# Starting a mixture-of-experts stage on tiles from half of the tokens, and summing its weighted rows in PSUM

**Profiler page.** How to read it: one execution, slowest core, us unless ns; L and a number is a source line. 1 busy time by engine, 2 the same in 40 slices (tenths; PEclk the granted TensorE clock), 3 DMA queues, 4 the chain that set the end, 5 groups by cost and what they waited for, 6 DMA issues and landing times.

```text
span 294.0 us, 5551 instructions
## 1 busy us (share of the span) xinstructions
PE 201.8 (69%) x1223; PEld 152.4 (52%) x1226; DVE 182.0 (62%) x902; ACT 139.1 (47%) x404; POOL 149.6 (51%) x185
## 2 busy tenths in 40 slices
PE   4989998897896533088799999999999970000000
PEld 2567765666554422033588888888888850000000
DVE  1354528879028997925056666766666681399994
ACT  2423335656203303340396777767768610052765
POOL 7000000777775777773037767767767775042330
PEclk9999999996699775559999999999999995555555
DMA  5970000111111111421423343343333110950113
GB/s 174 299 226 12 0 1 2 46 56 56 47 52 44 47 45 56 118 63 47 104 66 94 93 105 92 90 106 89 92 98 86 48 57 12 372 204 1 71 71 143
DMA packets 22372, 25.61 MB, mean 87 GB/s; under 512 B 4388, under 2 KB 16569, under 8 KB 22348
## 3 DMA queue, kind: packets, MB, share of 16 engines
q1 hardware_dynamic: 17958, 16.84, 19.2%
q0 software_dynamic: 4352, 8.50, 8.8%
q10 hardware_dynamic: 38, 0.01, 0.0%
HBM read 14.15 MB, written 11.71 MB: 88 GB/s over the span
## 4 chain that ended last, share of the span: by engine, by line
PE 47%; DVE 24%; POOL 8%; issue 8%; DMA 5%; ACT 5%; SPq 1%; ACTq 0%; POOLq 0%; DVEq 0%
PE bank L720 11%; PE bank L730 10%; POOL y_rows L1437 5%; POOL buckets L1429 4%; DVE by_token L1322 3%; PE bank L447 3%; PE bank L732 3%; PE bank L466 3%; PE bank L448 3%; DVE st L1334 2%; PE bank L707 2%; ACT pay L799 2%; PE bank L539 2%; PE bank L516 2%; DMA by_token<-y_rows 2%
## 5 line engine op out<-in xcount | busy, mean ns | idle before, releaser
L1429 POOL DMA_INDIRECT buckets<-pay,dest x64 | 63.2, 987 | 65.9 <-ACT pay L799 49.1
L1437 POOL DMA_INDIRECT y_rows<-powers_then_yb,row_ids x72 | 70.9, 985 | 41.4 <-DVE powers_then_yb L1287 23.4
L730 PE MATMUL bank<-w_sb,hidden 128*128 x288 | 47.8, 288 | 0.0
L903 ACT ACTIVATE hidden<-bank,bcol 128x128 f32<-128x128 f32 x144 | 41.0, 374 | 7.7 <-PE bank L720 7.6
L720 PE MATMUL bank<-xbT,x_tok 128*128 128x128 f32 x288 | 41.1, 287 | 0.0
L730 PEld LDWEIGHTS bank<-w_sb,hidden 128*128 128x128 f32 x288 | 37.7, 191 | 2.5
L720 PEld LDWEIGHTS bank<-xbT,x_tok 128*128 128x128 f32 x288 | 34.7, 191 | 2.2
L893 ACT ACTIVATE x_tok<-w_sb 128x256 f32 x72 | 26.3, 431 | 0.8 <-issue 0.8
L1287 DVE SCALAR_TENSOR_TENSOR powers_then_yb<-z1T,powers_then_yb,gbc 128x128 f32<-128x128 f32 x72 | 22.3, 350 | 5.7 <-DVE powers_then_yb L1283 0.7
L885 ACT ACTIVATE xbT<-bank 128x512 f32<-128x512 f32 x18 | 10.8, 597 | 29.8 <-PE bank L707 28.7
L942 ACT ACTIVATE by_token<-by_token,scale 128x128 f32<-128x128 f32 (+1 forms) x32 | 9.8, 388 | 29.9 <-DVE scale L1312 29.9
(11 more groups left out here) (169 smaller groups left out, 383.5 us busy)
## 6 DMA issues: line engine op xcount, KB each, us to landing
gates_then_xb<-buckets SPq DMA_DIRECT2D x72, 64.5 KB
by_token<-y_rows SPq DMA_DIRECT2D x8, 520.0 KB, 7.0
x_tok<-in_L_attn_x_dram SPq DMA_DIRECT2D x8, 256.0 KB, 4.8
out_dram<-x1b SPq DMA_DIRECT2D x8, 256.0 KB, 2.5
y_rows<-powers_then_yb,row_ids POOLq DMA_INDIRECT x72, 2.3
w_sb<-in_L_ffn_w_dram SPq DMA_DIRECT2D x1, 1024.0 KB
buckets<-pay,dest POOLq DMA_INDIRECT x64, 2.3
buckets<-pad SPq DMA_DIRECT2D x9, 64.5 KB, 2.6
```

The lines of the kernel that those rows point to most:

```text
L730: mm(ps_o[h][:, i * P:(i + 1) * P], hidden[q % 2][:, s, c, :], w2_sb[:, bass.ds(e * (FC * P) + c * P, P)], start=(c == 0), stop=False)
L903: ins = f(hidden[q % 2][:, s, c, :], ps_hid[(q % 2) * 2 + s // 2][:, at:at + P], ACT.Gelu, bias=bcol[:, bass.ds(e[s] * FC + BIAS_ROW + c, 1)])
L1429: pool.indirect_dma_start(buckets, bass.IndirectOffsetOnAxis(ap=dest[:, k, t:t + 1], axis=0), pay[k][:, t, :], None).then_inc(scattered, 16)
L1437: pool.indirect_dma_start(y_rows, bass.IndirectOffsetOnAxis(ap=row_ids[q][:, s:s + 1], axis=0), yb[q][:, s, :], None, bounds_check=TOKENS ...
```

**Timings so far.**

- median of three runs (lowest to highest): 295.02 us (294.75 to 295.34)
- the profiled execution: 295.8 us, span 294.0 us
- busy share of the span: PE 69%, DVE 62%, POOL 51%, PEld 52%, ACT 47%
- bucket scatters (POOL, 64): 63.2 us busy, first start 51.1 us, last 134.4 us
- row scatters (POOL, 72): 70.9 us busy, first start 151.0 us, last 246.7 us

**Reference program.**

```python
x = _layernorm(x + mixer(x), axis=-1)                 # x1: scan s = s @ A.T + uB_t; y = s @ Cm.T + D
scores = xt @ gate_w
ew, ei = jax.lax.top_k(scores, K)                     # K = 2 of E = 8
ew = jax.nn.softmax(ew, axis=-1)
...
h = jax.nn.gelu(jnp.einsum('td,edf->etf', xt, w1) + b1[:, None, :], approximate=False)
o = jnp.einsum('etf,efd->etd', h, w2) + b2[:, None, :]
y = _layernorm(xt[None, :, :] + o, ln_g[:, None, :], ln_b[:, None, :])
out = jnp.einsum('et,etd->td', wE, y)
...
x = _layernorm(x + ffn(x), axis=-1)
```

**Modification.** The tile list is made in two parts. After the fourth group, a product counts the rows so far, and DVE lists up to 24 full tiles (six batches) of them, in steps placed beside the routing of groups 4 and 5; the rest is listed after group 7. Batches 0 to 5 are loaded after the scatters of groups 0 to 3; the padding is written ahead of batch 4's load, and batch 6 waits for all scatters. `split_b2` moves from behind group 5 to ahead of group 4. PE and ACT take up batch 0 among the work of group 7. The weights of the choices are computed after the last expert batch. At the end, x1, the bias and both weighted rows are added by PE into the eight PSUM banks, by products with the identity; statistics and normalisation read PSUM, and POOL has no sums. The diff, cut to its core:

```diff
+    EARLY = (TOP * TOKENS // HALF // P - (E - 1)) // BT * BT
+    EARLY_BATCHES = EARLY // BT
...
             sp.wait_ge(table_ready, 1)
-            load_batch_of(sp, first_rows, tile_row, 0)
-            sp.wait_ge(pads_in, 16 * (E + 1))
-            scatters_done(sp)
+            scatters_done(sp, 0)
...
             def load_batch(b, q, turn):
-                if later(b, 1):
-                    load_batch_of(sp, first_rows, tile_row, b)
+                if isinstance(b, int) and b == NB:
+                    pad_buckets()
+                if isinstance(b, int) and b == EARLY_BATCHES:
+                    sp.wait_ge(table_ready, 2)
+                    sp.wait_ge(pads_in, 16 * (E + 1))
+                    scatters_done(sp, 1)
+                load_batch_of(sp, first_rows, tile_row, b)
...
             pe.wait_ge(table_ready, 1)
-            pe.wait_ge(x1b_ready, GROUPS)
-
-            scatters_done(pe)
-            pe.wait_ge(b2_steps, 2 * PARTS - 1)
-            for _ in range(IDLE_PRODUCTS):
-                mm(ps_hid[0][:], ident, R[:, 0:TPG, :].rearrange("p l d -> p (l d)"), start=True, stop=True)
+            pe.wait_ge(moe_weights_in, 16 * MOE_LOADS)
             transpose_batch(0, 0, 0)
-            transpose_batch(1, 1, 0)
+            ranks(GROUPS - 1)
             for h in range(BT // 2):
                 up(0, 0, h)
+            count_rows(GROUPS)
+            pe.wait_ge(b2_steps, 2 * PARTS - 1)
+            transpose_batch(1, 1, 0)
             batches(pe, expert_batch)
+
+            pe.wait_ge(wE_ready, 1)
...
+            pe.wait_ge(z_ready, BATCHES * 2)
+            pe.wait_ge(xbT_ready, BATCHES)
...
+            for g in range(GROUPS):
+                h, q = g // QUADS, g % QUADS
+                mm(bank[g][:].rearrange("p (j d) -> p j d", d=P), ident, pay[0][:, tiles_of(g), 0:P], start=True, stop=False)
+                mm(bank[g][:], wET[:, h, :], lnb_sb[:, tiles_of(q), :].rearrange("k j d -> k (j d)"),
+                   start=False, stop=False)
+            for g in range(GROUPS):
+                pe.wait_ge(t0_ready, g + 1)
+                mm(bank[g][:].rearrange("p (j d) -> p j d", d=P), ident, rows_by_token(g * TPG, TPG, 0),
+                   start=False, stop=False)
+                for j in range(TPG):
+                    t = g * TPG + j
+                    pe.wait_ge(t1_ready, t + 1)
+                    ins = mm(bank[g][:, block_of(j)], ident, yin[:, t * TOP + 1, 0:P], start=False, stop=(j == TPG - 1))
+                ins.then_inc(sums_ready, 1)
...
             act.wait_ge(table_ready, 1)
+            act.wait_ge(moe_weights_in, 16 * MOE_LOADS)
             for b in range(2):
                 load_experts(b, b)
-                for h in range(BT // 2):
-                    copy_w1(b, b, h)
+            for h in range(BT // 2):
+                copy_w1(0, 0, h)
+            copy_tokens(GROUPS - 1)
             copy_xbT(0, 0)
-            copy_xbT(1, 1)
+            normalise_x1(GROUPS - 1)
+            second_payload(GROUPS - 1)
...
             make_z1(QUADS)
+            split_b2()
+            first_tiles = early_table()
             for g in range(QUADS, GROUPS):
-                route_group(g)
+                route_group(g, first_tiles)
                 if g == QUADS + 1:
-                    split_b2()
+                    alone(first_tiles)
+            read_counts(2)
+            later_table()
...
-                    ins = stt(row, row, scale[:, bass.ds(t, 1), 1:2].rearrange("p a k -> p (a k)"),
-                              x1b[:, bass.ds(t, 1), :].rearrange("p a d -> p (a d)"), ALU.mult, ALU.add)
-                    if j % TPG == TPG - 1:
-                        ins.then_inc(t1_ready, 1)
+                    row = yin[:, t * TOP + 1, 0:P]
+                    ts(row, row, scale[:, t, 1:2], None, ALU.mult).then_inc(t1_ready, 1)
...
-                    ins = v.bn_stats(st2[:, j, :], yin[:, bass.ds((r * OT + j) * TOP + 1, 1), 0:P]
-                                     .rearrange("p a d -> p (a d)"))
+                    ins = v.bn_stats(st2[:, j, :], bank[r * (OT // TPG) + j // TPG][:, block_of(j % TPG)])
...
-            with pool.Fori(0, GROUPS) as g:
-                pool.wait_ge(t0_ready, g + 1)
-                pool.wait_ge(t1_ready, g + 1)
...
-                gp.tensor_tensor(second_rows, second_rows, first_rows, ALU.add).then_inc(sums_ready, 1)
```

More of the change, by code:

```diff
@@ L206, in mixer_moe_kernel @@
         wET = sb("wET", [P, HALF, P])
-        x1b = sb("x1b", [P, GROUPS * TPG, P])
-        cnt = sb("cnt", [1, 4, E])
+        out_rows = sb("out_rows", [P, GROUPS * TPG, P])
+        cnt = sb("cnt", [1, 8, E])
+        early_upto = sb("early_upto", [1, E + 1])
+        early_tiles = sb("early_tiles", [1, E + 1])
+        early_rows = sb("early_rows", [1, 1])
         cnt_i = sb("cnt_i", [1, E], I32)
@@ L278, in mixer_moe_kernel @@
         wET_ready = sem("wET_ready")
-        bias_product = sem("bias_product")
-        x1b_ready = sem("x1b_ready")
-        scattered = sem("scattered")
+        scattered = [sem(f"scattered{h}") for h in range(HALF)]
         counts_ready = sem("counts_ready")
+        counts_read = sem("counts_read")
         table_steps = sem("table_steps")
@@ L335, in batches @@
         def batches(engine, one):
-            for b in range(NB):
-                one(b, b, 0)
-            with engine.Fori(1, LOOPED) as i:
+            for b in range(2 * NB):
+                one(b, b % NB, b // NB)
+            with engine.Fori(2, LOOPED) as i:
                 for q in range(NB):
@@ L381, in _, with pad_buckets @@
             sp.dma_start(buckets[PAD_TILE:PAD_TILE + P, :], pad[:]).then_inc(pads_in, 16)
-            sp.wait_ge(pad_rows_ready, 1)
+            first_rows = registers(sp, "first_row")
             ends_of = registers(sp, "bucket_end")
[L384 to L388, removed]
-            sp.wait_ge(table_ready, 1)
-            load_batch_of(sp, first_rows, tile_row, 0)
-            sp.wait_ge(pads_in, 16 * (E + 1))
-            scatters_done(sp)
-            def load_batch(b, q, turn):
-                if later(b, 1):
-                    load_batch_of(sp, first_rows, tile_row, b)
+            sp.wait_ge(table_ready, 1)
+            scatters_done(sp, 0)
+            def pad_buckets():
+                sp.wait_ge(pad_rows_ready, 1)
+                for e0 in range(0, E, BT):
+                    sp.load(ends_of, pad_row[0:1, e0:e0 + BT])
+                    for r in values(sp, ends_of, E * CAP - P):
+                        sp.dma_start(buckets[bass.ds(r, P), :], pad[:]).then_inc(pads_in, 16)
+            def load_batch(b, q, turn):
+                if isinstance(b, int) and b == NB:
[5 more added lines that the diff above has]
+                load_batch_of(sp, first_rows, tile_row, b)
                 rows_at = values(sp, first_rows, PAD_TILE)
@@ L553, in ranks, with count_rows @@
                    start=False, stop=True).then_inc(ranks_ready, 1)
+            def count_rows(groups):
+                pe.wait_ge(dest_ready, TOP * groups)
+                mm(ps_rank[:, COUNT0:COUNT0 + E], ones[:], seen[:], start=True, stop=True).then_inc(counts_ready, 1)
             pe.wait_ge(ident_ready, 1)
@@ L669, in _ @@
                 carry_step(1, n)
+                if n == 1:
+                    count_rows(QUADS)
                 idle_products(2)
@@ L677, in _ @@
             ranks(4)
-            for g in range(5, GROUPS):
+            for g in range(5, GROUPS - 1):
                 tokens(g)
-                if g + 1 < GROUPS:
-                    mixer_out(g + 1)
+                mixer_out(g + 1)
                 ranks(g)
[L684 to L700, removed]
+            tokens(GROUPS - 1)
             def transpose_batch(b, q, turn):
@@ L705, in transpose_batch @@
                     pe.wait_ge(xbT_ready, b - 1)
+                elif b == 1:
+                    pe.wait_ge(counts_read, 2)
                 for s in range(BT):
@@ L714, in up @@
                     pe.wait_ge(w1_copied, (b + 1) * (BT // 2))
+                    if isinstance(b, int) and b == 0:
+                        pe.wait_ge(tokens_copied, 2 * GROUPS)
                 if later(b, 2):
@@ L737, in expert_batch @@
             def expert_batch(b, q, turn):
+                if isinstance(b, int) and b == EARLY_BATCHES:
+                    pe.wait_ge(table_ready, 2)
                 load_batch_of(pe, experts, tile_expert, b)
@@ L749, in _, with rows_by_token @@
             pe.wait_ge(table_ready, 1)
-            pe.wait_ge(x1b_ready, GROUPS)
-            scatters_done(pe)
-            pe.wait_ge(b2_steps, 2 * PARTS - 1)
-            for _ in range(IDLE_PRODUCTS):
-                mm(ps_hid[0][:], ident, R[:, 0:TPG, :].rearrange("p l d -> p (l d)"), start=True, stop=True)
+            pe.wait_ge(moe_weights_in, 16 * MOE_LOADS)
             transpose_batch(0, 0, 0)
-            transpose_batch(1, 1, 0)
+            ranks(GROUPS - 1)
             for h in range(BT // 2):
```

(134 more changed lines are left out.)

30 lines of the change are left out of this document (14 added, 16 removed).

**Estimate beforehand.** The prediction took POOL's scatters to bound the middle and DVE the end. From 295.0 us it took 16.5 us for the earlier last row scatter and 5.5 us at the end, giving 273 us, between 266 and 281 us.

**Effect.** The kernel now needs 5.4% less time.

The change makes the kernel faster: 279.63 us (277.88 to 280.56 in four runs) against 295.18 us of the kernel before, timed together; the ratio is 0.9461 with a 95% interval of 0.943 to 0.9492, so about 15.6 us are gained. The profiled execution took 280.12 us, with a span of 278.3 us (294.0 us before).

The account below looks back on a forecast made before the run.

Parts of the forecast that it names:

- The gap of POOL: Between bucket and row scatters: early loading of six batches fills POOL's 15.61 us idle time; first row scatter near 138.6 us.
- The delay ahead of it: POOL's second half of bucket scatters: `split_b2` ahead of group 4 on DVE delays it by 3 us.
- The pace of the row scatters: Middle of the kernel: POOL sets the pace, 71 steps of 1.29 us, 91.6 us; last row scatter near 230 us.
- The end: After the last row scatter starts, 47.3 us bounded by DVE: cheaper weighing and sums on PE gain 5.5 us.
- One reading under that step: End of the kernel before: DVE's weighing waits on POOL's sums and shares time with them, three rows taking 1.71 us.
- The sum: Whole kernel: 295.0 us less 16.5 us for the earlier last row scatter and 5.5 us at the end, 273 us.
- The strongest way to the other side: Early batches and final sums: PE's lower clock delays both, delayed groups eat the rest; about 298 us; slower: chance 0.03.

**Why the prediction was right, and where it was not.**

**The gap of POOL: right, and the main cause.** The prediction said that POOL, idle for 15.61 us between its last bucket scatter and its first row scatter, would go from one to the other without a pause once six expert batches were loaded early, with the first row scatter near 138.6 us. The first row scatter started at 137.12 us, 0.30 us after the scatter before it. This is the main cause of the 15.6 us gained: with only the early start undone (the first batch loaded when all bucket scatters are done, PE and ACT in the order that this needs, and the rest of the change kept), the idle stretch came back (18.53 us between the two starts) and the kernel took 300.54 us, some 20 us more than with the whole change and 5.2 us more than the kernel before. So the early start carries the whole gain. The rest of the change, alone, costs time: 2.9 us until the last bucket scatter, and 1.9 us in the gap, where PE, no longer kept at work ahead of the experts, started them at a granted clock of 0.61 instead of 1.00.

**The delay ahead of it: its size is not settled.** The prediction charged 3 us for the splitting of the second layer's bias into bf16 parts (`split_b2`), which now stands ahead of group 4 on DVE. The last bucket scatter started 1.5 us later than before in the profiled execution of the change, and 2.9 to 3.3 us later (137.32, 137.36 and 137.70 us) in those of three kernels whose programs are the same up to the end of the split. Part of this lies ahead of the split: the first bucket scatter, too, started 0.2 to 0.9 us later than the 51.10 us of before. Counted from it, the delay is 0.6 us in the change's execution and 2.5 to 2.7 us in the three. In the three it stands in POOL's wait for the first rows of group 4, 4.9 us instead of 2.2 us. PE's granted clock from 64 to 76 us was 0.86 in the first and 0.68 to 0.71 in the three; whether that makes the difference was not tried. So the 3 us were about right for three executions and too much for one, and the 1.5 us that the first row scatter came ahead of the forecast are luck of that execution as far as the runs show: in the two other kernels with the early start it came at 138.62 and 138.96 us.

**The pace of the row scatters: off by 2.7 us.** The prediction let POOL alone set it, 71 steps of 1.29 us, 91.6 us. The 71 steps took 94.3 us. PE was busy for all 69 us between 150 and 219 us and needed 5.42 us for a batch, while four scatters need 5.16 us. The kernel before had already shown it: its 71 steps took 95.7 us, not 91.6 us, with PE busy for all of 150 to 219 us there too, and the prediction passed over the difference as "hardly more". With the small bias product taken out of each tile PE came down to 4.07 us a batch, and the row scatters took 92.1 us.

**The end: the step that failed.** The prediction gave the end, with the sums in PSUM and a cheaper weighing, a gain of 5.5 us, a size for which it gave no terms. From the start of the last row scatter to the end of the span it was 47.3 us before and 46.9 us after, a gain of 0.4 us; with the early start undone and the new end kept it was 47.7 us. DVE did become quicker: its weighing of the first two rounds was over 5.06 us after the first scales (247.03 - 241.97) instead of 8.65 us (265.53 - 256.88). But the change had also put the weights of the choices behind the last expert rows, and so PE could start its 16 products of x1 and bias only at 230.97 us. They kept it until 246.60 us, the first two of them at the lower clock (3.62 us, where two later ones took 1.72 us), although ACT had weighed the first four rows by 243.2 us, and DVE then waited for PE. In the last round PE came out of an idle time of 2.77 us and ran a sum of 512 columns in 2.08 us. With nothing but four of these products moved behind the first sums, DVE's first statistics no longer waited, that sum took 1.13 us, and the stretch from the last row scatter to the end shrank to 43.3 us, 4.0 us less than before. And the new end alone, put into the kernel before, gave a ratio of 0.9979 (0.9938 to 1.002), no gain that can be told from none. So the step that failed is the 5.5 us for the end: DVE's saving was there, but the end had come to hang on PE, and PE's order and its lower clock spent it. One reading under that step was off as well. In the kernel before, the weighing did not wait for POOL's sums, it ran longer beside one: three rows took 1.71 us from 263.83 us on, with a sum of POOL running from 264.07 to 265.39 us, where the five rows before them took 1.21 us.

**The sum.** Forecast were 22 us, 16.5 and 5.5; measured are 15.6 us. By the two profiled executions, 5.1 us were lost against the forecast at the end and 2.7 us in the pace, and 1.5 us were won by the earlier first row scatter. The time, 279.6 us, lies inside the range of 266 to 281 us, near its slow end: the gap, right in mechanism and size, was by far the largest term, and the range had room for what the end and the pace fell short.

**The strongest way to the other side: it came in part.** The prediction named, as what could turn the change into a loss, PE at its lower clock in the early batches and in the final sums. PE did run at it in both. The granted clock was 0.50 from 122 to 130 us and 1.00 from 134 us on; it was 0.50 again in PE's first product for x1 and bias, from 230.97 to 233.05 us, and 1.00 from 234.6 to 247 us. These are its two levels, 1.2 and 2.4 GHz. The Trainium skill, TensorE: Matmul & The Clock Gate, section "What's actually happening", has these as two levels, 1.2 GHz by default and 2.4 GHz when TensorE is busy; the trace agrees, the product of 512 columns at 230.97 us took 2.08 us for its two halves, and the one at 245.58 us took 1.02 us from its start to its end. The early batches at the lower clock did not delay the first row scatter, since POOL was still writing buckets until 136.8 us, and DVE's first finished rows, from 134.4 us on, lay ready when it was done. They may have cost part of the 2.7 us in the pace: PE limits the row scatters from 170 us on, and batches finished sooner would have put that off; how much was not measured. At the end the lower clock did cost: the first two products for x1 and bias took 1.9 us longer than two later ones, and the last round lost about 1.5 us.

**What to carry to other kernels.**

An engine that works in order through two phases of the same pace is best fed so that the second phase's first item is ready when the first phase ends; what that is worth can be read from its idle time at the seam, 15.6 us here, and nearly all of it came out. When one limit is lifted, look for the engine just behind it: PE's 5.42 us a batch stood 5% above POOL's 5.16 us, and this was in the rows before. Work that is moved to another engine still needs a place in that engine's order: with sixteen products in front of the first sum the end gained 0.4 us, and with four of them moved behind the first sums it came out 3.6 us shorter.

**What the runs showed of the hardware.**

The product that adds the second layer's bias, three rows of bf16 between float32 products, is busy for 0.225 us by the profile and takes some 0.16 us of PE's time from start to start. Leaving out the four of a batch shortened a batch not by 0.64 us but by 1.35 us (from 5.42 to 4.07 us, PE busy throughout in both), 0.34 us for each. The products around it make up most of the difference: from start to start, eight matmul instructions of the second layer with two bias products took 1.49 us (161.33 to 162.82 us, with the whole change), and eight without them 0.89 us (159.92 to 160.81 us, without the bias product), so that the eight themselves went from 0.89 us to about 1.17 us. Why they take longer beside it was not tried.

While DVE splits the bias, some of POOL's bucket scatters take 1.6 to 1.7 us instead of 0.95 us. The timelines of POOL and of DVE's casts with the whole change:

```profile
86.39 1.63 POOL L1516 DMA_INDIRECT buckets<-pay,dest  x1 [0.30 <-issue]
88.32 1.72 POOL L1516 DMA_INDIRECT buckets<-pay,dest  x1 [0.30 <-issue]
90.34 0.95 POOL L1516 DMA_INDIRECT buckets<-pay,dest  x1 [0.30 <-issue]
```

```profile
87.21 0.68 DVE L1309 CAST b_parts<-b_rest 3x1024 bf16<-3x1024 f32 x1
...
89.23 0.68 DVE L1309 CAST b_parts<-b_rest 3x1024 bf16<-3x1024 f32 x1
```

The two long scatters end at 88.02 and 90.04 us, each 0.13 us after a cast of DVE (87.89 and 89.91 us). The Trainium skill, SBUF — State Buffer, section "SBUF: two separate sides", says that GpSimd cannot write the descriptors of its DMAs while VectorE runs an operation that takes the port pair they share, and is let in when that operation ends. The trace agrees in the ends of both scatters.
